# Score products of two heads as row-tiled pairs in a two-layer transformer kernel

## What was changed

Two heads of a pair sit in partitions 0 to 47 and 64 to 111, and a score product reads its own head's rows alone: `Q[rows, ...]` and `K[rows, ...]` with `rows` in one 64-row half, so the key arrays hold no zeros and are half as large. The products of both heads are issued one after the other, into two banks. For the maxima there are now four banks in two pairs, and one reduction takes both banks of a pair. The turned maxima use the ring of `ST` in place of a bank of their own. The mask stays a product of 128 rows. A step's order is now scores of heads 0 and 1, maxima, turned maxima, sums, maxima, scores of heads 2 and 3. The loops over quads are unrolled. The fills of `Kn` and `Kr` go to VectorE, and those of `Qn` and `Qr` fall away.

```diff
-    full = [(i, j, 1, k, CH) for k in range(c) for i in range(TPC) for j in range(4)]
-    return full + [(i, j, n, c, (i + 1) * P) for i, n in ((0, 4), (1, 2), (2, 1), (3, 1)) for j in range(0, 4, n)]
+    full = [(i, a, 1, k, CH) for k in range(c) for i in range(TPC) for a in range(2)]
+    return full + [(0, 0, 2, c, P), (1, 0, 2, c, 2 * P)] + [(i, a, 1, c, (i + 1) * P) for i in (2, 3) for a in range(2)]
...
+        swapped = sb("swapped", [P, 2, P])
-        mask_ts = sb("mask_ts", [P, P], BF16)
+        mask16 = sb("mask16", [P, 2, P], BF16)
+        ident_sw = sb("ident_sw", [P, P], BF16)
-        Kn = sb("Kn", [P, 2, 2, 3 * CH], BF16)
+        Kn = sb("Kn", [P, 2, 3 * CH], BF16)
-        Kr = sb("Kr", [P, 2, 2, T], BF16)
+        Kr = sb("Kr", [P, 2, T], BF16)
...
-        MX = psum("MX", [P, RING, 512])
+        MX = psum("MX", [P, 4, 512])
-        MT = psum("MT", [P, 512])
+        MT = MX[:, 3, :]
...
-            def max_block(L, g, b):
+            def max_pair(L, g, b):
...
-                if not (L == 0 and isinstance(g, int) and g == 0 and b < RING):
-                    pe.wait_ge(s_red, n - 2 if b >= RING - 1 else n - 1)
-                for h in range(heads):
-                    j = j0 + h
-                    dst = MX[:, b % RING, h * width:(h + 1) * width]
-                    mm = pe.matmul(dst, Q[:, j // 2, at + i * P:at + (i + 1) * P],
-                                   K[:, j // 2, j % 2, k * CH:k * CH + width], start=True, stop=k < c)
-                    if k == c:
-                        mm = pe.matmul(dst[:, i * P:(i + 1) * P], ident16[:, :], mask_ts[:, :], start=False, stop=True)
+                if n >= 2:
+                    pe.wait_ge(s_red, n - 1)
+                for x in range(heads):
+                    dst = [MX[:, 2 * (n % 2) + h, x * width:(x + 1) * width] for h in range(2)]
+                    for h in range(2):
+                        rows = slice(ROWS * h, ROWS * h + MROW)
+                        mm = pe.matmul(dst[h], Q[rows, a0 + x, at + i * P:at + (i + 1) * P],
+                                       K[rows, a0 + x, k * CH:k * CH + width], start=True, stop=k < c)
                     if k == c:
+                        for h in range(2):
+                            mm = pe.matmul(dst[h][:, i * P:(i + 1) * P], ident16[:, :], mask16[:, 0, :],
+                                           start=False, stop=True)
                 mm.then_inc(s_max, 1)
...
-            def scores(L, g, u, j):
+            def scores(L, g, u, a):
...
-                if not (L == 0 and isinstance(g, int) and g == 0 and 4 * u + j < RING):
-                    pe.wait_ge(s_exp, idx - 2)
-                bank = ST[:, (4 * u + j) % RING, :]
+                n = use(L, g, u, 2 * a)
+                if n + 1 >= RING:
+                    pe.wait_ge(s_exp, n + 1 - RING + 1)
                 for tile, t0, col in tiles:
-                    mm = pe.matmul(bank[:, col:col + CH - t0], K[:, j // 2, j % 2, tile * P:(tile + 1) * P],
-                                   Q[:, j // 2, at + t0:at + CH], start=True, stop=True)
-                mm.then_inc(s_st, 1)
+                    for h in range(2):
+                        rows = slice(ROWS * h, ROWS * h + MROW + 3)
+                        mm = pe.matmul(ST[:, (n + h) % RING, col:col + CH - t0], K[rows, a, tile * P:(tile + 1) * P],
+                                       Q[rows, a, at + t0:at + CH], start=True, stop=True)
+                        if tile == tiles[-1][0]:
+                            mm.then_inc(s_st, 1)
...
                 scores(L, g, u, 0)
-                max_blocks(0)
-                scores(L, g, u, 1)
-                max_blocks(1)
+                max_pairs(0)
+                if rows_of(g, u):
+                    max_rows(L, *rows_of(g, u))
                 if u >= LAG:
-                    sums(L, g, u - LAG, new)
+                    sums(L, g, u - LAG, g == 0)
...
-                max_blocks(2)
...
-                scores(L, g, u, 2)
-                max_blocks(3)
+                max_pairs(1)
                 if not more and u >= OUT_STEP:
                     out_stages(L, u - OUT_STEP, EARLY)
-                scores(L, g, u, 3)
+                scores(L, g, u, 1)
...
-                    dve.reduce_max(maxp[:, c % 2, 4 * i + j:4 * i + j + heads, k],
-                                   MX[:, b % RING, 0:heads * width].rearrange("p (h n) -> p h n", h=heads), AX_X)\
-                       .then_inc(s_red, 1)
+                    dve.reduce_max(maxp[:, c % 2, 4 * i:4 * i + 4, k].rearrange("p (a h) -> p h a", h=2)
+                                   [:, :, a0:a0 + heads],
+                                   MX[:, 2 * (n % 2):2 * (n % 2) + 2, 0:heads * width]
+                                   .rearrange("p h (a n) -> p h a n", a=heads), AX_X).then_inc(s_red, 1)
```

More of the change, by code:

```diff
@@ L87, with pairs_of @@
 RING = 3
-def blocks_of(c):
-    full = [(i, j, 1, k, CH) for k in range(c) for i in range(TPC) for j in range(4)]
-    return full + [(i, j, n, c, (i + 1) * P) for i, n in ((0, 4), (1, 2), (2, 1), (3, 1)) for j in range(0, 4, n)]
-BLOCKS = [(c, *block) for c in range(NC) for block in blocks_of(c)]
-NMAX = len(BLOCKS)
-MAX_END = [max(b for b in range(NMAX) if BLOCKS[b][0] == c) + 1 for c in range(NC)]
+def pairs_of(c):
+    full = [(i, a, 1, k, CH) for k in range(c) for i in range(TPC) for a in range(2)]
+    return full + [(0, 0, 2, c, P), (1, 0, 2, c, 2 * P)] + [(i, a, 1, c, (i + 1) * P) for i in (2, 3) for a in range(2)]
+PAIRS = [(c, *pair) for c in range(NC) for pair in pairs_of(c)]
+NMAX = len(PAIRS)
+MAX_END = [max(b for b in range(NMAX) if PAIRS[b][0] == c) + 1 for c in range(NC)]
 TURN = STEP0[3] - 3
 def blocks_done():
-    cost = [n * width + P // 2 for _, _, _, n, _, width in BLOCKS]
+    cost = [2 * n * width + P for _, _, _, n, _, width in PAIRS]
     share = [sum(cost[:n]) / sum(cost) for n in range(NMAX + 1)]
@@ L125, in start_done @@
 def start_done():
-    ends = [(0, MAX_END[1] - 6), (1, MAX_END[1]), (STEP0[2] - 3, MAX_END[2]), (CUT, DONE[CUT])]
+    ends = [(0, MAX_END[1] - 3), (1, MAX_END[1]), (STEP0[2] - 3, MAX_END[2]), (CUT, DONE[CUT])]
     return [a + (b - a) * (u - u0) // (u1 - u0) for (u0, a), (u1, b) in zip(ends, ends[1:]) for u in range(u0, u1)] + \
@@ L136, with rows_of, bank_uses, use @@
 EARLY = TPC * (NC - 1)
+def rows_of(g, u):
+    new = g == 0 and u < CUT
+    ahead, c = (START_ROWS_AT if new else ROWS_AT).get(u, (QUADS, 0))
+    return (g + ahead, c) if g + ahead < QUADS else None
+def bank_uses():
+    at = {(0, 0): 0}
+    for g in range(QUADS):
+        for u in range(NSTEP):
+            for j in range(4):
+                if j == 2 and rows_of(g, u):
+                    at[rows_of(g, u)] = len(at)
+                at[g, u, j] = len(at)
+    return at
+USE = bank_uses()
+NUSE = len(USE)
+def use(L, *what):
+    return NUSE * L + USE[what]
 MLP1 = [("gate", 0), ("gate", 1), ("turn", 3), ("h1", 0), ("h1", 1), ("h2", 0), ("h2", 1), ("out", 0), ("gate", 2),
@@ L243, in program @@
         s_ang = [sem("s_ang0"), sem("s_ang1")]
-        s_cst = sem("s_cst")
+        s_half = sem("s_half")
+        s_vz = sem("s_vz")
+        s_vones = sem("s_vones")
+        s_knones = sem("s_knones")
+        s_krones = sem("s_krones")
         s_c16 = sem("s_c16")
@@ L331, in load_keys @@
                 for h in range(2):
-                    load(K[ROWS * h:ROWS * h + MROW, :, h, k * CH:(k + 1) * CH], k_quad, g, h, k, landed)
+                    load(K[ROWS * h:ROWS * h + MROW, :, k * CH:(k + 1) * CH], k_quad, g, h, k, landed)
             def load_near(g, k):
@@ L387, in _ @@
                 if L == 0:
-                    sp.wait_ge(s_cst, 11)
+                    sp.wait_ge(s_krones, 1)
                 for k in range(NC - 1):
@@ L395, in _ @@
                 place_max(L, 0, 2)
-                with sp.Fori(0, QUADS - 1) as g:
+                for g in range(QUADS - 1):
                     back(L, g, True)
@@ L408, in _ @@
         def _(pool):
[L410 to L426, removed]
+            pool.memset(mhalf[:, :], -0.5).then_inc(s_half, 1)
+            pool.memset(Vq[:, :, :, :], 0.0).then_inc(s_vz, 1)
+            pool.wait_ge(s_vz, 1)
+            pool.memset(Vq[:, :, :, HD:HD + 1], 1.0).then_inc(s_vones, 1)
+            pool.wait_ge(s_half, 1)
             def add_bias(phase, name, c):
@@ L451, in take_values @@
                 pool.tensor_copy(Vq[:, TPC * k:TPC * (k + 1), :, 0:HD],
-                                 V[:, TPC * k:TPC * (k + 1), bass.ds(4 * g, 4), :]).then_inc(s_vq, 1)
+                                 V[:, TPC * k:TPC * (k + 1), 4 * g:4 * g + 4, :]).then_inc(s_vq, 1)
             def clear_early(L, g, u):
                 G = QUADS * L + g
-                if not (L == 0 and isinstance(g, int) and g == 0 and u == DIAG[0]):
+                if G or u != DIAG[0]:
                     pool.wait_ge(s_tri, len(DIAG) * G + DIAG.index(u))
```

(143 more changed lines are left out.)

34 lines of the change are left out of this document (11 added, 23 removed).

## What the kernel has to compute

```python
x = _layernorm(x + L0_attn(x))   # causal, rotary positions, 4 key/value groups
x = _layernorm(x + L0_ffn(x))    # 128 -> 512, gelu, 512 -> 128
x = _layernorm(x + L1_attn(x))   # causal, 16 key/value heads
x = _layernorm(x + L1_ffn(x))    # silu(x w1) * (x w2), two 512x512 layers, 512 -> 128
# attention, for each head:
scores = jnp.einsum('bhqd,bhkd->bhqk', q, k) / jnp.sqrt(jnp.float32(HD))
scores = jnp.where(causal, scores, -jnp.inf)
weights = jax.nn.softmax(scores, axis=-1)
ctx = jnp.einsum('bhqk,bhkd->bhqd', weights, v)
```

## Where the time went without the edit

| | before |
|---|---|
| median of 3 runs | 1177.54 us (1177.13 to 1178.63) |
| span of the profiled execution | 1176.5 us |
| TensorE busy | 1105.9 us (94%) |
| VectorE busy | 830.1 us (71%) |
| ScalarE busy | 697.2 us (59%) |
| GpSimd busy | 176.8 us (15%) |
| share of TensorE in the chain that ended last | 77% |

### Profiler output for the unedited kernel

The page is one execution under the profiler, slowest core; times in us unless marked ns, Lnnn a source line. Parts: engine busy times, 40 slices in busy tenths (PEclk is TensorE's granted clock), DMA queues, the critical chain, the costliest instruction groups (busy, mean ns, idle before and its releaser), DMA issues.

```text
span 1176.5 us, 22670 instructions
## 1 busy us (share of the span) xinstructions
PE 1105.9 (94%) x6752; PEld 450.2 (38%) x6752; DVE 830.1 (71%) x1624; ACT 697.2 (59%) x1368; POOL 176.8 (15%) x327
## 2 busy tenths in 40 slices
PE   6689999899999999997799999999999999899996
PEld 3232333333333334464233333333333334445544
DVE  7999888788878884337998888888888854400402
ACT  2155667677767778744356777677677778421320
POOL 7400002011100221312100020002011300100000
PEclk9699999999999999999999999999999999999998
DMA  5640000001010100005300010100001000000000
GB/s 190 222 174 15 29 22 15 19 27 35 2 33 13 34 2 2 2 1 188 102 1 28 16 35 7 36 21 15 15 28 34 1 2 1 1 0 1 19 0 18
DMA packets 37719, 41.33 MB, mean 35 GB/s; under 512 B 4208, under 2 KB 35952, under 8 KB 37488
## 3 DMA queue, kind: packets, MB, share of 16 engines
q1 hardware_dynamic: 36080, 32.79, 9.1%
q10 hardware_dynamic: 1536, 7.29, 1.7%
HBM read 26.03 MB, written 13.63 MB: 34 GB/s over the span
## 4 chain that ended last, share of the span: by engine, by line
PE 77%; DVE 15%; issue 3%; ACT 2%; DMA 1%; SPq 1%; POOL 0%; ACTq 0%; POOLq 0%; DVEq 0%
PE OT L642 21%; PE ST L624 18%; PE MX L596 17%; DVE maxp L1028 12%; PE ST L822 9%; PE MX L759 2%; PE MX L599 2%; ACT work L887 2%; PE ST L773 1%; PE MX L706 1%; PE ST L811 1%; PE MT L607 1%; DVE X L1072 1%; PE OT L751 1%; PE MT L727 1%
## 5 line engine op out<-in xcount | busy, mean ns | idle before, releaser
L1028 DVE TENSOR_REDUCE maxp<-MX 128x1 f32<-128x512 f32 (+3 forms) x1120 | 683.0, 668 | 102.8 <-PE MX L596 51.7
L887 ACT ACTIVATE work<-ST 128x512 f32<-128x512 f32 (+1 forms) x1152 | 580.9, 575 | 267.2 <-PE ST L624 263.1
L642 PE MATMUL OT<-work,Vq 128*32 128x512 f32 (+3 forms) x2560 | 294.7, 542 | 1.6 <-POOL work L464 1.6
L596 PE MATMUL MX<-Kn,Qn 128*128 128x512 bf16 (+3 forms) x768 | 252.0, 352 | 24.4 <-DVE maxp L1028 14.7
L624 PE MATMUL ST<-Qn,Kn 128*128 128x512 bf16 (+3 forms) x768 | 218.9, 341 | 9.8 <-issue 5.3
L596 PE MATMUL MX<-Kr,Qr 128*128 128x512 bf16 (+3 forms) x512 | 178.3, 363 | 4.0 <-DVE maxp L1028 3.7
L624 PE MATMUL ST<-Qr,Kr 128*128 128x512 bf16 (+3 forms) x512 | 156.4, 360 | 2.0 <-ACT work L887 0.5
L596 PEld LDWEIGHTS MX<-Kn,Qn 128*128 128x128 bf16 x768 | 74.7, 98 | 179.4 <-DVE maxp L1028 149.4
L822 PE MATMUL ST<-work,W 128*128 128x512 f32 x256 | 110.2, 592 | 0.0
L624 PEld LDWEIGHTS ST<-Qn,Kn 128*128 128x128 bf16 x768 | 70.7, 98 | 86.4 <-ACT work L887 40.5
L461 POOL TENSOR_TENSOR waited<-mhalf 128x4 f32<-128x4 f32 x96 | 19.0, 198 | 555.7 <-ACT work L887 555.7
(11 more groups left out here) (114 smaller groups left out, 623.3 us busy)
## 6 DMA issues: line engine op xcount, KB each, us to landing
Kr<-k_all SPq DMA_DIRECT2D x64, 96.0 KB, 2.3
Qn<-q_all SPq DMA_DIRECT2D x48, 96.0 KB, 2.3
Kn<-k_all SPq DMA_DIRECT2D x48, 96.0 KB, 2.3
W<-pack ACTq DMA_DIRECT2D x1, 3658.0 KB, 15.5
q_all<-O SPq DMA_DIRECT2D x8, 384.0 KB, 2.7
k_all<-O SPq DMA_DIRECT2D x8, 384.0 KB, 3.3
q_all<-O SPq DMA_DIRECT2D x8, 256.0 KB, 3.0
k_all<-O SPq DMA_DIRECT2D x8, 256.0 KB, 3.3
```

What stands on the lines that cost most here:

```text
L596: mm = pe.matmul(dst, Q[:, j // 2, at + i * P:at + (i + 1) * P], K[:, j // 2, j % 2, k * CH:k * CH + width], start=True, stop=k < c)
L642: mm = pe.matmul(OT[32 * j:32 * j + 32, t0:CH], Vq[:, tile, j, :], probs[:, u % SLOTS, j, col:col + CH - t0], start=(tile == 0), stop=(u i ...
L887: act.activation(probs[:, u % SLOTS, j, 0:WIDTH[u]], ST[:, (4 * u + j) % RING, 0:WIDTH[u]], ACT.Exp).then_inc(s_exp, 1)
L1028: dve.reduce_max(maxp[:, c % 2, 4 * i + j:4 * i + j + heads, k], MX[:, b % RING, 0:heads * width].rearrange("p (h n) -> p h n", h=heads), ...
```

## On the chip

Run time went up by 10.8%.

The changed kernel takes 1304.1 us (median of 4 runs, 1301.3 to 1309.6) against 1178.1 us of before (median of 4 runs, one more than above): 1.1079 times as long, 95% interval 1.1051 to 1.1106. Its profiled execution spans 1301.4 us at a mean granted TensorE clock of 0.892; that of before spanned 1176.5 us at 0.984.

A forecast was written before the change was run, and what follows sets the result against it. The prediction took the attention step, a cycle through TensorE and the Exp, as the bound: unchanged at 2.83 us, plus about 41 us for the mask, less perhaps 15 us given back, gave 1203 us, between 1110 and 1270.

The forecast's parts named there:

- A pair costs one product: Attention score and maximum products: eight run as four pairs, each costing one product, 0.23 us, taking 0.9 us from a step.
- The step stays at 2.83 us: Full-width attention step: 1.06 us uncovered wait through the Exp plus 1.77 us of other work, 2.83 us as before.
- A sum of durations at full clock: Full-width attention step: durations read from the kernel before were added to 2.83 us, with no term for a lower clock.
- The mask costs 41 us by its tiling changes: Mask products between the pairs: 256 groups, two tiling changes each at 0.08 us, add about 41 us.
- Narrow steps, the start and fewer reductions give back 15 us: Narrow steps, the start without GpSimd fills and fewer reductions together give back perhaps 15 us.
- On the other side, a step of VectorE's 2.5 us and about 1085 us: Attention step: Exp's leg shorter or partly hidden, step falls to 2.5 us, time near 1085 us; chance of faster 0.34.

## Afterwards

### Why the prediction was wrong: the mechanism held, the clock was left out

The main cause of the longer time is an exposed wait, which the prediction had; what the prediction added to the unchanged step was too small. Running the heads in pairs takes 0.9 us of work from TensorE in each step, but the new order puts the second score pair of a step right ahead of the next step's first pair, and that one needs a bank which ScalarE must first read. Putting the sums between the two pairs (and ScalarE's copy of them where that needs it), and nothing else, brings the kernel from 1304.1 to 1153.4 us, below the 1178.1 us of before; steps of full width fall from 2.83 to 2.39 us.

While that wait stands, a full-width step without a mask is no shorter than before, and all that is added elsewhere lengthens the kernel: 126 us, where 26 were forecast. An estimate from the points below: the lower clock 47 us in six of the eight quads, the mask's tiling changes 41 to 46 us (as forecast), the two last quads some 20 us and all outside the quads 5 us, where 15 us were to be given back; the rest lies in the two first quads, and there the causes aren't separated.

Point by point:

- *A pair costs one product.* Right: two products of 512 columns side by side take 0.38 us, and the next pair starts 0.22 to 0.23 us after the start of the first.
- *The step stays at 2.83 us, as 1.77 us of work and a wait of 1.06 us for the Exp.* Right to a hundredth: score pairs came at 303.01, 305.84 and 308.67 us. Extra products put into the wait left it at 2.83 us.
- *A sum of durations at full clock, with no term for the clock itself.* This is the step that failed most. All terms were durations of the kernel before, in which TensorE ran nearly all the time at 2.4 GHz (granted clock 0.984). In the changed kernel it was 0.892: 223 us of the attention ran at 1.2 GHz, against 7 us. Two quads of the same instructions took 115.3 us with 10.2 us of it and 126.5 us with 41.0 us, so that each such microsecond cost 0.36 us; two more such quads fit it (116.7 us with 13.7, 120.2 us with 23.9). An estimate from that for the six quads behind the first of each layer, with 130 us of it: 47 us of the 101 us by which the forecast fell short. For the first quads the cost isn't separated. The low clock is in part a result of the wait and of the mask: in these six quads it fell from 130 to 7 us with the sums moved, to 68 us with extra products put into the wait, and to 20 us with the mask in 64-row halves.
- *The mask costs 41 us by its tiling changes.* Right in size at full clock: 0.16 to 0.18 us for each of 256 groups, 41 to 46 us. The middle quads of the changed kernel say the same: without their time at 1.2 GHz (0.36 us for each) they are 111.6 us by estimate, 5.5 us above the 106.1 us of before, for 32 groups. But its effect was larger: with the mask in 64-row halves alone the time fell by 61 us to 1243.4 us, since the clock of the four middle quads, between 0.84 and 0.96, rose to 1.00, and their time fell from 478.7 to 424.4 us. The Trainium skill, "TensorEngine Tiling (Array Packing)", section Tiling Modes, says that a change of tiling mode drains TensorE; the trace agrees as far as it shows, with 0.77 us for two groups with changes and 0.45 us for two without.
- *Narrow steps, the start and fewer reductions give back 15 us.* Wrong, the second step that failed. Counted from Exp to Exp, steps of 256 columns became longer (1.56 to 2.29 us, 2.03 to 2.29 us at full clock): TensorE is still idle for 0.47 us behind their second pair. The first Exp came 1.9 us later. The 19th step of a quad, where TensorE now waits for the maxima of the last chunk, took 4.72 us at full clock (with the mask in halves), against 3.3 us before. In the last quads, steps that were 2.73 us became 3.31 us: the output stages now lie between the score pairs, on the chain, as two first pairs 3.31 us apart show in the timeline of the changed kernel. With the mask in halves a last quad took 110.9 us, 10.2 us of it at 1.2 GHz; less 0.36 us for each of these it is some 10 us longer than before (97.2 us). The two first pairs:

```profile
520.03 0.39 PE L643 MATMUL ST<-Qr,Kr 51*128 51x512 bf16 x2 [0.69 <-ACT work L895]
...
521.34 0.66 PE L715 MATMUL MX<-W,O 128*128 128x128 f32 x4
...
522.27 0.39 PE L643 MATMUL ST<-Qr,Kr 51*128 51x512 bf16 x2
...
523.34 0.39 PE L643 MATMUL ST<-Qr,Kr 51*128 51x512 bf16 x2 [0.69 <-ACT work L895]
```

- *On the other side, a step of VectorE's 2.5 us and about 1085 us, if the wait were hidden.* The change itself didn't hide it. With the sums moved all but 0.25 us of it was covered and the step fell to 2.39 us, but the whole came to 1153.4 us: the middle quads gained 7 to 10 us each (98.7 to 99.7 us, against 106.1 to 108.9), where 36 steps shorter by 0.33 us would give 12, and the first ones were longer than before (130.4 and 128.5 us).

What stays open: the two first quads are together 30 us longer than before, and still 12.5 us longer with the sums moved (130.4 and 128.5 us against 122.7 and 123.7). They run at a clock of 0.80 and 0.87, and their mask groups (36 in each) would cost some 6 us each at the price above. But filling the gaps took 48 us of half-clock time from them and only 4 us of their length; what holds them wasn't taken apart.

### What to carry to other kernels

Work taken from the busiest engine is only worth what the next limit leaves; write down the new step as a cycle through all engines, with the latency of each handover, before counting the gain. When two products become one unit that needs two of three banks, look at what stands between one unit and the next, and put independent work there: here 1.1 us of sums in the right place were worth 151 us. And take TensorE's clock as a result of the change: durations from a kernel at 0.984 gave a sum that was too short for one at 0.892, so put a second sum beside it, for a part of the time at the lower clock.

### What the hardware showed beyond that

A quad (four heads) is 36 steps. The gaps of 0.69 us ahead of the first score pair of each step did not make the clock fall by themselves: no fall began in the long rows of even 2.83 us steps of a middle quad. In the six quads behind the first ones, 14 stretches at 1.2 GHz began: six in the 19th step, one in each quad, five in the first step, and three in the 5th or 27th. The first, 19th and 27th steps hold masked groups; the 5th comes right after one that does. In the 19th step TensorE also waits for the maxima of the last chunk, as the timeline of the changed kernel shows:

```profile
826.98 0.28 PE L643 MATMUL ST<-Qn,Kn 51*128 51x256 bf16 x2 [0.69 <-ACT work L895]
...
828.99 0.33 PE L625 MATMUL ST<-ident,nmax 128*12 128x128 bf16 x3 [1.73 <-DVE nmax L1056]
...
829.22 1.64 PE L662 MATMUL OT<-work,Vq 128*32 128x512 f32 x5
```

After 0.69 and 1.73 us without work the sums run on at half the speed (1.64 us for five products). Either remedy raised the clock there: with the mask as products of 64 rows (1243.4 us), or with the sums behind the second score pair (1153.4 us), the 19th steps of the middle quads showed no fall at all, though the other cause was still in place. Nor does the length of the gap alone decide: with the mask in halves TensorE stood idle even longer at this place, and the same five products took 1.02 us, at full clock:

```profile
356.77 0.28 PE L645 MATMUL ST<-Qn,Kn 51*128 51x256 bf16 x2 [0.69 <-ACT work L897]
359.10 0.33 PE L627 MATMUL ST<-ident,nmax 128*12 128x128 bf16 x3 [2.05 <-DVE nmax L1058]
...
359.33 1.02 PE L664 MATMUL OT<-work,Vq 128*32 128x512 f32 x5
```

What decides isn't shown.
